# Scores and maxima of an attention as four matmuls of 32 columns each

## The chip, the cores and the metric

The kernel runs on one core of a Trainium2 chip. The metric is the device time of one execution in microseconds (us); lower is better. The engines are TensorE (PE, matmuls; its weight loads are listed as PEld), VectorE (DVE), ScalarE (ACT), GpSimd (POOL) and SyncE (SP, which issues most DMAs).

## The reference

The layer takes x of 4 x 1024 tokens with 256 features, normalises each token, and adds to x the sum of an attention and of a mixture of experts, both made from the normalised tokens. The attention has 16 heads of 16 features; queries and keys are sums of two projections, one of them turned by position:

```python
query = qt_c + qt_r
key = kt_c + kt_r
attn = jnp.einsum('bhqd,bhkd->bhqk', query, key) / scale
attn = jax.nn.softmax(attn, axis=-1)
out = jnp.einsum('bhqk,bhkd->bhqd', attn, value)
```

The mixture takes 512 tokens for each of eight experts by the gate's scores, and runs two layers with a gelu between them for each expert. The change touches the attention alone.

## The kernel before

**Stages.** The first part (to about 197 us of the profiled execution) loads and normalises x, makes queries, keys and values, and sorts out which token goes to which expert. The second (to about 458 us) runs the eight experts, and in their shadow already computes the maxima of the first attention group. The third, to the end, is the attention: 4 rows (`b`, one for each batch), in each 4 groups of 4 heads (`g`), in each 16 passes of a loop over `p` (`attend_row`, L1353). Rows 0 and 3 are written out, rows 1 and 2 are one loop of the hardware, in which the values that waits compare with are computed in registers.

**Number format.** A query or key of 16 features in f32 is kept as six parts in bf16, so that a product over 96 rows (`KROWS`) gives the f32 score; three more rows (`AUG` = 99) subtract the maximum of the query's row of scores. Values and the exponentials are f32, and the profile lists one f32 matmul as two instructions.

**What one pass over p issues on TensorE**, in this order:

- at `i` = 0 and `i` = 2 what the side stream has for that slot (`side_use`, L1251). Mostly this is a maximum for one of the next two groups: two matmuls of 96 rows, 128 queries as weights and 512 keys each as the moving operand (L1259), into the two PSUM banks from 4 or from 6, which VectorE then reduces to one maximum a query (L946). Some slots hold other work instead or ahead of it: "neg" turns the maxima (L1261), "norm" turns four tiles of results (L1265), "turn" eight (L1269), and "out" is the last projection of half a row (L1274);
- four scores, one for each head `i`: 99 rows, 128 keys as weights, 512 queries as moving operand (L1382), each into one of three PSUM banks in turn. ScalarE takes its exp into SBUF (L745). A score waits until the exp of the score three before it is done, as that had the same bank;
- the four values of the pass before (`values`, L1340): weights of 17 columns (16 features and a one, which gives the sum of the exponentials), moving operand the exponentials, 128 rows and 512 columns. Head `j` writes to the partitions from 32 `j` of one bank, that is, the four run in the four column groups of the array:

```python
ins = mm(PS[LO * j:LO * j + VW, PVB, :], Vg[:, g % 2, kt, j, :], expP[:, p % RING * PAIRS_KT + i // G4, j, :],
         start=kt == 0, stop=kt == KT - 1)
```

In a group the side stream has 33 entries for 32 slots, so the last slot holds two. An entry waits on TensorE until VectorE has done with the entry two before it, and where the entry ahead of it is its source, or where it is the first of a group, with all before it.

**Before the attention.** The first group's maxima run among the matmuls of the experts by a line of their own (L1296); those for the head start of the second group, seven and one "neg", run in `side_use` among the matmuls of the last expert (`lead_uses`, by L1319).

**Other work in column groups.** The gate's logits (L1080) and the first head's projections (L1172) are f32 matmuls of 32 columns of weights and 512 moving columns, four for four column groups of one bank. L1236 counts tokens with 256 matmuls of 32 by 32, all in the first column group.

**What sets the order.** It is written out by hand: each engine runs its own list, and semaphores hold the lists together. A matmul that waits stops the matmuls behind it.

Of the kernel before, what the change touches and what calls it, by code (L numbers as in the profile page):

```python
# [14 lines left out]
P = 128  # L15
# [25 lines left out]
AUG = KROWS + 3  # L41
BISECT = 26
LO, HI = 32, 16
# [61 lines left out]
def side_stream(g, first, last):  # L105

    seq = [] if last and g == NG - 1 else [("max", n, 1) for n in range(AHEAD, MAXES)] + [("neg",)]
    if not (last and g >= NG - 2):
        seq = seq[:-1] + [("max", 0, 2), ("max", 1, 2)] + seq[-1:] + [("max", n, 2) for n in range(2, AHEAD)]
    extra = {}  # L110
    if not (first and g == 0):
        extra[6] = ("norm", 1)
    extra[22] = ("norm", 0)
    if g == 0 and not first:
        extra |= {9: ("turn", 0), 13: ("out", 0), 18: ("turn", 1), 26: ("out", 1)}
    if last and g == NG - 1:
        extra |= {25: ("turn", 0), 29: ("out", 0)}
    out = []
    pace = max(1.0, len(seq) / SLOTS)
    at = 0  # L120
    for slot in range(SLOTS):
        upto = min(len(seq), int(pace * (slot + 1) + 1e-6))
        out.append(([extra[slot]] if slot in extra else []) + seq[at:upto])
        at = upto
    assert at == len(seq)
    return out
# [6 lines left out]
def program(nc, x, folds, wo, cols, bo, gate, fc1, b1, fc2, b2, const,  # L133
            acc, table, qk, out):
    ctx = ExitStack()
    with ctx:
# [3 lines left out]
        def sem(name):  # L140
            return ctx.enter_context(nc.semaphore(name))
# [65 lines left out]
        at = [0]  # L207
# [73 lines left out]
        qkb = [qkbuf[:, n, :, :, :] for n in range(2)]  # L281
# [3 lines left out]
        PS = ctx.enter_context(nc.psum_tensor("PS", [P, 8, 512], F32))  # L285
# [9 lines left out]
        s = {n: sem(n) for n in names}  # L295
# [11 lines left out]
        def score_bank(g, tile):  # L307
            return SCORES[(g * TILES + tile) % 3]
# [5 lines left out]
        def side_base(b):  # L314

            if isinstance(b, int):
                return LEAD if b == 0 else LEAD + U_FIRST + (b - 1) * U_MID
            return b * U_MID + (LEAD + U_FIRST - U_MID)
# [3 lines left out]
        def side_bank(first, k):  # L322

            return SIDE[(k if first else U_FIRST + k) % 2]

        def flat_stream(g, first, last):
            return [u for p in side_stream(g, first, last) for u in p]

        def before_group(g, first, last):

            return sum(uses(first, last)[:g])
# [724 lines left out]
        def _(pe):  # L1056
            pe.sem_inc(s["o_ready"], 1)
            mm = nc.tensor.matmul
# [87 lines left out]
            def third(k):  # L1146
                half_third(2 * k)
                half_third(2 * k + 1)
# [84 lines left out]
            for e in range(E):  # L1233
                pe.wait_ge(s["hi_done_oh"], 1 + e // (E // 2))
                for t in range(NT):
                    last = mm(PS[0:LO, 2, e * 2 * HI:(e + 1) * 2 * HI], oh_lo[:, :, t, e], oh_hi[:, :, :, t, e].rearrange("p w l -> p (w l)"),  # L1236
                              start=t == 0, stop=t == NT - 1)
# [4 lines left out]
            for q in range(4):  # L1242
                last = mm(PS[LO * q:LO * (q + 1), 2, 0:E * 4], ident[0:LO, 0:LO], token[0:LO, :, 4 * q:4 * q + 4],
                          start=True, stop=True)
# [3 lines left out]
            for k in range(12, THIRDS):  # L1248
                third(k)

            def side_use(u, count, bank, g, n, done):  # L1251


                pe.wait_ge(s["side_done"], done)
                if u[0] == "max":
                    q, k = (qkb[(g + u[2]) % NG][0:KROWS, o, :, :] for o in range(2))
                    j, qt = divmod(u[1], QT)
                    for half in range(2):
                        ins = mm(PS[:, bank + half, :], q[:, j, qt * P:(qt + 1) * P], k[:, j, half * 512:(half + 1) * 512], start=True, stop=True)  # L1259
                elif u[0] == "neg":  # L1260
                    ins = nc.tensor.transpose(PS[0:G4 * QT, bank, 0:P], nmax[:, (g + 1) % 2, :], ident)  # L1261
                elif u[0] == "norm":
                    pe.wait_ge(s["pv_done"], 2 * n + 1 if u[1] == 0 else 2 * n)
                    for t in range(4):
                        ins = nc.tensor.transpose(PS[:, bank, t * P:(t + 1) * P], pvs[:, u[1], t * P:(t + 1) * P], ident)  # L1265
                elif u[0] == "turn":
                    for kb in range(KB):
                        for t in range(4):
                            ins = nc.tensor.transpose(PS[:, bank + kb, t * P:(t + 1) * P], O[:, u[1] * 4 + t, kb * P:(kb + 1) * P], ident)  # L1269
                else:  # L1270
                    for t in range(4):
                        q0 = (u[1] * 4 + t) * P
                        for kb in range(KB):
                            ins = mm(PS[:, bank + t // 2, t % 2 * D:(t % 2 + 1) * D], OT[:, kb, q0:q0 + P], w_o[:, kb, :], start=kb == 0, stop=kb == KB - 1)  # L1274
                ins.then_inc(s["side_ready"], 1)
# [64 lines left out]
            def values(g, n, p, first):  # L1340

                pe.wait_ge(s["exp_done"], n * TILES + (p + 1) * PTILES)
                if p == 0:
                    pe.wait_ge(s["vg_done"], n + 1)
                if p % HALF_P == 0 and not (first and p == 0):
                    pe.wait_ge(s["pv_done"], 2 * n + p // HALF_P)
                for i in range(PTILES):
                    kt, j = p % HALF_P * PAIRS_KT + i // G4, i % G4
                    ins = mm(PS[LO * j:LO * j + VW, PVB, :], Vg[:, g % 2, kt, j, :], expP[:, p % RING * PAIRS_KT + i // G4, j, :],  # L1349
                             start=kt == 0, stop=kt == KT - 1)  # L1350
                ins.then_inc(s["pv_ready"], 1)

            def attend_row(b, first, last):  # L1353
                for g in range(NG):
                    n = b * NG + g
                    k = before_group(g, first, last)
                    stream = side_stream(g, first, last)
                    flat = [None] + flat_stream(g, first, last)
                    at = 0
                    pe.wait_ge(s["aug_in"], n * 48 + 48)  # L1360
                    if not (last and g >= NG - 2):
                        pe.wait_ge(s[f"qk_in{(g + 2) % NG}"], (b + (g + 2) // NG) * 192 + 192)
                    for p in range(PAIRS_G):
                        for i in range(PTILES):
                            tile = p * PTILES + i
                            number = n * TILES + tile
                            kt, j, half = p % HALF_P * PAIRS_KT + i // G4, i % G4, p // HALF_P
                            for slot in [p * len(BEFORE_TILE) + m for m, at_tile in enumerate(BEFORE_TILE) if at_tile == i]:
                                for u in stream[slot]:
                                    if first and k == 0:  # L1370
                                        pe.wait_ge(s["o_done"], E + 1)
                                    use = side_base(b) + k
                                    source = {"neg": ("max", MAXES - 1, 1), "turn": ("norm", u[-1]), "out": ("turn", u[-1])}.get(u[0])
                                    side_use(u, use, side_bank(first, k), g, n, use if flat[at] == source else use - 1)
                                    k += 1
                                    at += 1
                            if g == 0 and tile == 0:
                                if not first:
                                    pe.wait_ge(s["exp_done"], number)
                            elif not (first and g == 0 and tile < 3):  # L1380
                                pe.wait_ge(s["exp_done"], number - 2)
                            mm(PS[:, score_bank(g, tile), :], qkb[g][0:AUG, 1, j, kt * P:(kt + 1) * P],  # L1382
                               qkb[g][0:AUG, 0, j, half * 512:(half + 1) * 512], start=True, stop=True).then_inc(s["sc_ready"], 1)
                        if p > 0:
                            values(g, n, p - 1, first and g == 0)
                        elif not (first and g == 0):
                            values((g - 1) % NG, n - 1, PAIRS_G - 1, False)

            attend_row(0, True, False)
            with pe.Fori(1, B - 1) as b:  # L1390
                attend_row(b, False, False)
            attend_row(B - 1, False, True)
            values(NG - 1, B * NG - 1, PAIRS_G - 1, False)
            for k, u in enumerate(tail_uses):
                side_use(u, TAIL + k, SIDE[k % 2], 0, B * NG, TAIL + k)
# [47 lines left out]
```

## Time and profile before

| | |
|---|---|
| three timed executions | 1270.43, 1273.65, 1276.57 us; median 1273.65 |
| profiled execution | 1271.1 us, of which the span of its instructions is 1269.3 us |
| TensorE busy | 1178.1 us (93%), 6098 matmuls and as many weight loads |
| VectorE busy | 825.0 us (65%) |
| ScalarE busy | 681.4 us (54%) |
| GpSimd busy | 183.6 us (14%) |
| mean granted clock of TensorE | 0.974 of full speed |

Busy time is the union of the instructions of an engine. Matmuls are pipelined: a matmul of 512 bf16 columns is listed with some 380 ns, and another starts 216 ns later, so rates are read from starts. In the rows below "x2" is a merged run of like instructions, whose time goes from the first start to the last end. "L1259" is the line of the kernel; "96\*128 96x512" are rows and columns of the weights and the moving operand. What stands in brackets is the time that the engine was idle before the row, and what ended it; "issue" is a wait for nothing that the profile shows. The granted clock is a share of 2.4 GHz.

### The profile page before, as it was taken

Reading aid. Unit: us, or ns where it says so; the run is one execution under the profiler, and the core shown is the slowest. Engines: PE = TensorE matmul, PEld = TensorE weight load, DVE = VectorE, ACT = ScalarE, POOL = GpSimd, SP = SyncE. Lnnn points to the kernel's source line nnn. Section 1 sums busy time; section 2 is a strip of 40 time slices with the busy share of each in tenths; the row PEclk is TensorE's granted clock in tenths of the full one; section 3 lists DMA queues with packets and bytes.
Section 4 is the critical chain, followed back from the end, with each engine's and each line's share of the span. In section 5 each row is a group of like instructions: output and inputs, shape, how many; then the busy total and the mean of one; then the engine's idle time right before and its main releaser. Section 6 shows DMA issues by size and latency. Waiting matters only on the chain.

```text
span 1269.3 us, 17560 instructions
## 1 busy us (share of the span) xinstructions
PE 1178.1 (93%) x6098; PEld 503.7 (40%) x6098; DVE 825.0 (65%) x1165; ACT 681.4 (54%) x1252; POOL 183.6 (14%) x132
## 2 busy tenths in 40 slices
PE   4998957999999999999999999989999999999987
PEld 4753623666666642222234323223332233422213
DVE  6479534333333368888887888877788888788701
ACT  3665122111111236767765677766577776577784
POOL 2215241344443210001000001000001000001000
PEclk9998787999999989999999999999999999999999
DMA  9264185377733110340330413311124113011000
GB/s 319 76 135 140 48 237 153 105 154 154 154 105 104 17 18 8 44 84 2 50 51 1 85 22 64 52 23 31 29 57 84 28 25 51 1 35 34 2 1 34
DMA packets 76139, 89.44 MB, mean 70 GB/s; under 512 B 13840, under 2 KB 60432, under 8 KB 75920
## 3 DMA queue, kind: packets, MB, share of 16 engines
q1 hardware_dynamic: 69904, 79.71, 28.1%
q0 software_dynamic: 6144, 8.56, 3.5%
q8 instruction: 53, 0.87, 0.3%
q14 instruction: 38, 0.31, 0.1%
HBM read 58.32 MB, written 29.52 MB: 69 GB/s over the span
## 4 chain that ended last, share of the span: by engine, by line
PE 76%; DVE 9%; issue 4%; POOL 4%; DMA 3%; ACT 3%; SPq 2%; DVEq 0%; ACTq 0%; POOLq 0%
PE PS L1349 19%; PE PS L1259 17%; PE PS L1382 16%; PE PS L1324 7%; PE PS L1308 3%; DVE marks L946 3%; POOL acc L583 2%; PE PS L1274 2%; PE PS L1159 2%; PE PS L1141 2%; PE PS L1265 1%; ACT expP L745 1%; DVE arena L989 1%; PE PS L1236 1%; DMA arena<-table,idx 1%
## 5 line engine op out<-in xcount | busy, mean ns | idle before, releaser
L946 DVE TENSOR_REDUCE marks<-PS 128x1 f32<-128x1024 f32 x512 | 605.1, 1219 | 188.3 <-PE PS L1259 108.4
L745 ACT ACTIVATE expP<-PS 128x512 f32<-128x512 f32 x1024 | 532.2, 602 | 263.4 <-PE PS L1382 260.4
L1349 PE MATMUL PS<-expP,Vg 128*17 128x512 f32 x2048 | 269.7, 599 | 0.1
L1382 PE MATMUL PS<-arena 99*128 99x512 bf16 x512 | 155.3, 380 | 6.8 <-ACT expP L745 6.2
L1259 PE MATMUL PS<-arena 96*128 96x512 bf16 x512 | 153.7, 381 | 5.9 <-DVE marks L946 5.9
L1382 PE MATMUL PS<-qkbuf 99*128 99x512 bf16 x512 | 157.6, 385 | 0.9 <-ACT expP L745 0.6
L1259 PE MATMUL PS<-qkbuf 96*128 96x512 bf16 x448 | 136.9, 387 | 12.1 <-DVE marks L946 4.6
L718 ACT ACTIVATE arena<-PS,arena 128x512 f32<-128x512 f32 x64 | 43.9, 687 | 188.0 <-PE PS L1308 188.0
L1308 PE MATMUL PS<-arena,expP 128*128 128x512 f32 x256 | 122.3, 600 | 1.6 <-DVE arena L996 1.6
L1324 PE MATMUL PS<-expP,arena 128*128 128x256 f32 x512 | 114.2, 379 | 0.0
L533 POOL COPY Vg<-V 128x544 f32 (+1 forms) x16 | 10.7, 710 | 644.4 <-PE PS L1349 644.4
L1324 PEld LDWEIGHTS PS<-expP,arena 128*128 128x128 f32 x512 | 96.6, 190 | 16.1 <-issue 2.7
L1259 PEld LDWEIGHTS PS<-arena 96*128 96x128 bf16 x512 | 39.0, 97 | 135.6 <-issue 74.6
L1382 PEld LDWEIGHTS PS<-arena 99*128 99x128 bf16 x512 | 48.3, 97 | 104.4 <-ACT expP L745 61.8
L1382 PEld LDWEIGHTS PS<-qkbuf 99*128 99x128 bf16 x512 | 50.3, 98 | 84.5 <-ACT expP L745 35.7
L1259 PEld LDWEIGHTS PS<-qkbuf 96*128 96x128 bf16 x448 | 34.5, 98 | 123.9 <-issue 63.6
L583 POOL DMA_INDIRECT acc<-arena,idx x32 | 50.2, 1570 | 172.2 <-DVE arena L1018 164.9
L1308 PEld LDWEIGHTS PS<-arena,expP 128*128 128x128 f32 x256 | 48.9, 192 | 50.3 <-issue 42.3
L1349 PEld LDWEIGHTS PS<-expP,Vg 128*17 128x17 f32 x2048 | 33.9, 95 | 68.4 <-issue 59.7
L1015 DVE TENSOR_TENSOR arena<-PS,arena 128x1024 f32<-128x1024 f32 x8 | 9.8, 1223 | 62.5 <-PE PS L1324 62.5
L648 ACT ACTIVATE arena<-PS,bias 128x512 bf16<-128x512 f32 x32 | 20.1, 682 | 55.8 <-PE PS L1141 43.6
L507 POOL TENSOR_TENSOR arena<-arena 128x1024 bf16<-128x1024 f32 x16 | 34.3, 2147 | 92.3 <-ACT arena L654 92.2
(161 smaller groups left out, 823.5 us busy)
## 6 DMA issues: line engine op xcount, KB each, us to landing
expP<-fc SPq DMA_DIRECT2D x16, 1024.0 KB
qkbuf<-qk SPq DMA_DIRECT2D x96, 128.0 KB, 6.1
arena<-qk SPq DMA_DIRECT2D x96, 128.0 KB, 5.3
qk<-arena SPq DMA_DIRECT2D x16, 384.0 KB, 3.6
qk<-arena SPq DMA_DIRECT2D x16, 336.0 KB, 3.0
qkbuf<-x SPq DMA_DIRECT2D x8, 512.0 KB, 8.7
table<-qkbuf SPq DMA_DIRECT2D x8, 512.0 KB, 10.6
acc<-expP SPq DMA_DIRECT2D x8, 512.0 KB, 3.1
```

The costliest lines, as they stand in the source:

```text
L507: nc.gpsimd.tensor_tensor(out=parts[:, c % 2, o, :, 2, :], in0=rest[:, c % 2, o, :, :], in1=parts[:, c % 2, o, :, 1, :], op=ALU.subtract). ...
L583: nc.gpsimd.indirect_dma_start(acc, bass.IndirectOffsetOnAxis(ap=idx[:, e, sl:sl + 1], axis=0), res[:, cc, sl, :], None, compute_op=ALU.ad ...
L718: nc.scalar.activation(hT[:, f // 4, f % 4, :], PS[:, 2 + f % 2, :], ACT.Gelu_apprx_tanh, bias=b1_s[:, cc, f:f + 1]).then_inc(s["hT_done"], 1)
L745: nc.scalar.activation(expP[:, p % RING * PAIRS_KT + i // G4, i % G4, :], PS[:, score_bank(g, tile), :], ACT.Exp, scale=SCALE).then_inc(s[ ...
L946: return nc.vector.tensor_reduce(nmax[:, which, n], PS[:, bank:bank + 2, :].rearrange("p b k -> p (b k)"), AX.X, ALU.max, negate=True)
L1141: last = mm(PS[:, third_bank(k) + eo, :], (w_q, w_k)[o][:, kb, eo * P:(eo + 1) * P], xnT[:, kb, c * CH:(c + 1) * CH], start=kb == 0, stop= ...
L1159: last = mm(PS[:, third_bank(c) + t // 2, (t % 2) * D:(t % 2 + 1) * D], xnT[:, k, n * P:(n + 1) * P], w_v[:, k, :], start=k == 0, stop=k = ...
L1259: ins = mm(PS[:, bank + half, :], q[:, j, qt * P:(qt + 1) * P], k[:, j, half * 512:(half + 1) * 512], start=True, stop=True)
L1308: last = mm(PS[:, 2 + f % 2, :], fc1_s[cc][:, k, f * P:(f + 1) * P], yT[:, k, :], start=k == 0, stop=k == KB - 1)
L1324: last = mm(PS[:, 4 + sl // 2, sl % 2 * D:(sl % 2 + 1) * D], hT[:, f // 4, f % 4, sl * P:(sl + 1) * P], fc2_s[cc][:, f, :], start=f == 0, ...
L1349: ins = mm(PS[LO * j:LO * j + VW, PVB, :], Vg[:, g % 2, kt, j, :], expP[:, p % RING * PAIRS_KT + i // G4, j, :], start=kt == 0, stop=kt == ...
L1382: mm(PS[:, score_bank(g, tile), :], qkb[g][0:AUG, 1, j, kt * P:(kt + 1) * P], qkb[g][0:AUG, 0, j, half * 512:(half + 1) * 512], start=True ...
```

## The change

A helper, `by_quarters`, issues a product as four: for each quarter `q` the weights are 32 of the 128 columns, the moving operand is the same, and the output goes to the partitions from 32 `q` of the same bank. The maxima in `side_use` and the scores in `attend_row` go through it; the semaphore is raised by the last quarter. Rows, banks, waits and the order of the products stay, as do L1296, the turns, the outputs and the values.

```diff
+            def by_quarters(bank, rows, at, moving):
+
+                for q in range(4):
+                    ins = mm(PS[LO * q:LO * (q + 1), bank, :], rows[:, at + LO * q:at + LO * (q + 1)], moving, start=True, stop=True)
+                return ins
+
             def side_use(u, count, bank, g, n, done):
...
                     for half in range(2):
-                        ins = mm(PS[:, bank + half, :], q[:, j, qt * P:(qt + 1) * P], k[:, j, half * 512:(half + 1) * 512], start=True, stop=True)
+                        ins = by_quarters(bank + half, q[:, j, :], qt * P, k[:, j, half * 512:(half + 1) * 512])
...
-                            mm(PS[:, score_bank(g, tile), :], qkb[g][0:AUG, 1, j, kt * P:(kt + 1) * P],
-                               qkb[g][0:AUG, 0, j, half * 512:(half + 1) * 512], start=True, stop=True).then_inc(s["sc_ready"], 1)
+                            by_quarters(score_bank(g, tile), qkb[g][0:AUG, 1, j, :], kt * P,
+                                        qkb[g][0:AUG, 0, j, half * 512:(half + 1) * 512]).then_inc(s["sc_ready"], 1)
```

## Rows read from the trace of the kernel before

**Rows 1.** The page's chain that ended last: shares of the span by line.

```profile
PE PS L1349 19%; PE PS L1259 17%; PE PS L1382 16%; PE PS L1324 7%; PE PS L1308 3%; DVE marks L946 3%; POOL acc L583 2%; PE PS L1274 2%; PE PS L1159 2%; PE PS L1141 2%; PE PS L1265 1%; ACT expP L745 1%; DVE arena L989 1%; PE PS L1236 1%; DMA arena<-table,idx 1%
```

**Rows 2.** The page's groups: busy us, mean ns of one | idle before.

```profile
L946 DVE TENSOR_REDUCE marks<-PS 128x1 f32<-128x1024 f32 x512 | 605.1, 1219 | 188.3 <-PE PS L1259 108.4
...
L1349 PE MATMUL PS<-expP,Vg 128*17 128x512 f32 x2048 | 269.7, 599 | 0.1
```

**Rows 3.** Timeline, TensorE, a step outside the loop: start us, us, engine, line, tiles.

```profile
615.95 0.60 PE L1259 MATMUL PS<-qkbuf 96*128 96x512 bf16 x2
...
616.82 0.59 PE L1259 MATMUL PS<-qkbuf 96*128 96x512 bf16 x2
...
617.84 1.05 PE L1349 MATMUL PS<-expP,Vg 128*17 128x512 f32 x8
618.82 0.60 PE L1259 MATMUL PS<-qkbuf 96*128 96x512 bf16 x2
```

**Rows 4.** Timeline, weight loads of the same step, in brackets the idle before.

```profile
617.51 0.10 PEld L1382 LDWEIGHTS PS<-arena 99*128 99x128 bf16 x1 [0.38 <-ACT expP L745]
617.84 0.13 PEld L1349 LDWEIGHTS PS<-expP,Vg 128*17 128x17 f32 x8 [0.23 <-issue]
```

**Rows 5.** Timeline, weight loads of the first heads, two sets.

```profile
127.97 0.13 PEld L1172 LDWEIGHTS PS<-arena,w_h 128*32 128x32 f32 x4 [0.30 <-issue]
...
128.40 0.13 PEld L1172 LDWEIGHTS PS<-arena,w_h 128*32 128x32 f32 x4 [0.30 <-issue]
```

**Rows 6.** Timeline, TensorE, two sets of values in the loop.

```profile
686.15 1.05 PE L1349 MATMUL PS<-expP,Vg 128*17 128x512 f32 x8
...
688.97 1.05 PE L1349 MATMUL PS<-expP,Vg 128*17 128x512 f32 x8
```

**Rows 7.** Timeline, TensorE, gate's logits and the matmul behind them.

```profile
34.28 1.03 PE L1080 MATMUL PS<-arena,w_gate 128*32 128x512 f32 x8
35.24 0.70 PE L1159 MATMUL PS<-w_v,arena 128*128 128x256 f32 x2
```

**Rows 8.** Timeline, TensorE, f32 and bf16 on the whole array.

```profile
434.74 0.38 PE L1296 MATMUL PS<-qkbuf 96*128 96x512 bf16 x1
434.96 1.88 PE L1308 MATMUL PS<-arena,expP 128*128 128x512 f32 x4
...
442.78 0.27 PE L1261 MATMUL PS<-consts,marks 128*32 128x128 f32 x1
442.89 0.81 PE L1324 MATMUL PS<-expP,arena 128*128 128x256 f32 x3
```

**Rows 9.** The chain in order of time: start us, us, what.

```profile
133.92 14.85 PE PS L1236 x256
```

**Rows 10.** Windows: stretch, us, busy us by engine (instructions), clock, DMA.

```profile
133.90:148.70 14.80, 14.78 (x256) 14.73 (x257) 9.37 (x12) 1.06 (x1) 2.14 (x1) 0.57 0.18 52
127.08:131.85 4.77, 4.77 (x49) 1.46 (x48) 4.77 (x18) 1.26 (x2) 2.73 (x2) 1.00 0.24 61
```

**Rows 11.** Timeline, VectorE and ScalarE in a step.

```profile
633.80 2.35 DVE L946 TENSOR_REDUCE marks<-PS 128x1 f32<-128x1024 f32 x2 [0.47 <-PE PS L1259]
...
634.07 2.06 ACT L745 ACTIVATE expP<-PS 128x512 f32<-128x512 f32 x4 [0.82 <-PE PS L1382]
```

**Rows 12.** Timeline, all engines, the step with three maxima.

```profile
600.33 3.48 DVE L946 TENSOR_REDUCE marks<-PS 128x1 f32<-128x1024 f32 x3 [0.52 <-PE PS L1259]
...
603.96 0.38 PE L1259 MATMUL PS<-qkbuf 96*128 96x512 bf16 x1 [0.33 <-DVE marks L946]
```

**Rows 13.** Timeline, TensorE, a step behind transposes of the sums.

```profile
661.66 0.60 PE L1382 MATMUL PS<-qkbuf 99*128 99x512 bf16 x2
662.20 0.60 PE L1259 MATMUL PS<-qkbuf 96*128 96x512 bf16 x2
```

**Rows 14.** Timeline, TensorE, the last group, without maxima.

```profile
1223.18 1.05 PE L1349 MATMUL PS<-expP,Vg 128*17 128x512 f32 x8
...
1225.63 1.05 PE L1349 MATMUL PS<-expP,Vg 128*17 128x512 f32 x8
```

## The prediction

> **What bounds the kernel now.** I read the chain of waits first: TensorE holds 76% of it, and the lines of the attention, values (L1349), maxima (L1259) and scores (L1382), 52% [rows 1]. So the change sits on the path. The groups of instructions say less there than they seem to: the values show 0.1 us idle before them [rows 2], but the ends of matmuls are modelled, so lost time is not seen as idle. I therefore went to the timeline of TensorE and read starts only.
>
> I call one pass of the loop over p a step; there are 256 (4 rows of attention, 4 groups, 16 steps). A step issues max, score, score, max, score, score (each "max" two matmuls, so eight matmuls of 512 columns in all) and then the four values, which stand as eight matmuls, since each f32 product is two instructions. Outside the loop one step takes 618.82 - 615.95 = 2.87 us [rows 3]. Its parts:
> - Four of the eight products go from 615.95 to 616.82 [rows 3], 0.217 us each; eight are 1.73 us.
> - The last score loads at 617.51, after 0.38 us in which loads waited for ScalarE's exp [rows 4]. Eight products from 615.95 would have put it at 615.95 + 7 x 0.216 = 617.46: it is some 0.05 us late.
> - The values start at 617.84 [rows 3], 0.33 us after that load, where a product takes 0.216: a gap of 0.11 us.
> - Four matmuls in the four column groups take 0.43 us together: the first heads, of the same form (32 columns of weights, 512 moving, f32), load their sets at 127.97 and 128.40 [rows 5]. Two such sets for the values are 0.86 us. The next maximum starts 618.82 - 617.84 = 0.98 us after them [rows 3]: a gap of 0.12 us.
>
> 1.73 + 0.05 + 0.11 + 0.86 + 0.12 = 2.87. In the loop rows the exp is early enough and the step is 688.97 - 686.15 = 2.82 us [rows 6]. So 0.23 us of every step is lost going into column groups and out again.
>
> Is it the column groups, or the change between bf16 and f32? The gate's logits are f32 in column groups, and the f32 matmul on the whole array behind them starts at 35.24; their eight listed matmuls start at 34.28 and are two sets, which end streaming at 35.14 [rows 7]. The gap of 0.10 us is there without a change of type. And bf16 to f32 on the whole array goes without one: 434.74 to 434.96 is one product [rows 8]. So the gap belongs to the change of shape.
>
> **The change, part by part.** (a) Every product of L1259 and L1382 becomes four, each with 32 columns of weights, for the four column groups, with the same moving operand. What does such a product of four cost? No row shows bf16 with 512 moving columns in this form. Lower bound: a quarter streams 512 columns like the whole product, 0.216 us, and the four share the array as in [rows 5], where the four loads span 0.13 us, one being 0.110 long, so quarters follow each other by 0.007 us. Upper bound: no sharing, 4 x 0.216 = 0.86 us. I take 0.216, with the last quarter 0.02 us late, since in [rows 5] sets follow each other by exactly the time of one of their matmuls, and those of the values do inside the step.
>
> Loads: each product has four loads in place of one. In [rows 5] the loads of a set start while the set before streams in the same groups and lie fully beside it. The Trainium skill, in "TensorE: Matmul & The Clock Gate", Part 3 ("The mechanism"), says otherwise: a weight load overlaps a running matmul only when its row group differs, and here all quarters use all rows. By that rule every load would be paid, and the change would lose; the trace disagrees, and I keep it as a rival.
>
> The same page of the Trainium skill, under "Measured speedup vs the span model", gives 3.07-fold for four packed matmuls, not 4-fold; by that figure a product would be some 0.28 us and the kernel near 1340, an estimate. Sets 0.43 us apart in [rows 5] speak for four.
>
> (b) Issue. A step has 40 pairs of load and matmul in place of 16. The densest stream of pairs in the trace, 256 with 32 moving columns, takes 14.85 us [rows 9], 0.058 us a pair, and that at a granted clock of 0.57, against 1.00 for the first heads [rows 10]. 40 x 0.058 = 2.32 us, under the 2.59 us of streaming in a step. So issue hides, with 0.27 us to spare.
>
> (c) The gaps of 0.11 and 0.12 us go wherever values are preceded and followed by maxima or scores. The new sum is 8 x 0.216 + 0.86 = 2.59 us. What is late next is the wait of the last score for the exp of the first one, three banks back: the first score starts at 616.39 (one product pair before 616.82), the last loads at 617.51, 1.12 us later; with the late quarter 1.14. So outside the loop the step is 0.43 (first max) + 1.14 + 0.22 + 0.86 = 2.65 us, saving 0.22; in the loop rows it is 2.59 to 2.60, saving 0.22 too. VectorE's two reductions take 2.35 us and ScalarE's four exps 2.06 us of a step [rows 11], so neither becomes the bound of an ordinary step, though VectorE has only 0.25 left.
>
> (d) Where it saves less:
> - 14 groups have a step with three maxima. The next step's first maximum waits for all three reductions: reductions from 600.33 for 3.48 us, next maximum at 603.96 after 0.33 us of idle [rows 12]. That stretch is VectorE's and stays: 14 steps save nothing.
> - 31 steps begin with four transposes of the sums, on the whole array. They gain a change behind them (0.10 us), but there the second maximum comes 0.54 us after the scores began, where two scores need 0.43, waiting for VectorE [rows 13], which hides it. I take 0.20.
> - 14 steps hold the turns and outputs of a row of attention, whole-array work among products: nothing counted.
> - 15 steps hold the turn of the maxima (L1261), on the whole array too: 442.78 to 442.89 with no gap [rows 8]. It takes the place of a product twice as long or more, and the wait for the exp hides its two changes.
> - The last group has no maxima; its step is 1225.63 - 1223.18 = 2.45 us [rows 14], first score to last by the exp, then the values with both gaps. It saves 0.22 as well.
>
> Sum: 256 - 14 - 14 - 31 = 197 steps x 0.22 = 43.3; 31 x 0.20 = 6.2; together 49.5 us.
>
> (e) Added: seven maxima of the first group run between the last expert's matmuls, which stay on the whole array: two changes each, 7 x 0.21 = 1.5 us.
>
> Net 48 us from the profiled execution's 1271.1 us (span 1269.3 and 1.8 around it): 1223. The median of the runs shown is 2.55 us above that execution, so the forecast in its terms is 1273.65 - 48, rounded to **1225 us**.
>
> **Rivals.**
> 1. *Loads are paid.* If a quarter's load isn't made under the product before it, every product waits. Place: each of the eight products; price from [rows 9], where a load and matmul pair with almost no streaming is 0.058 us at the clock of 0.57, so 0.029 to 0.058. It decides at 0.22 / 8 = 0.028 us a product. At 0.058: 0.46 - 0.22 = 0.24 us x 242 steps = 58 us slower, 1332. For it: the values' loads don't start under the score before them, but with the values, at 617.84 [rows 4]. Against: [rows 5]. Chance 0.07.
> 2. *The quarters share the array badly* in bf16, by port or by bank, as all four read the same moving operand. It decides at the same 0.028 us a product. Two at a time, 0.43 us a product, is 8 x 0.216 - 0.22 = 1.5 us a step, some 1640; no sharing is 8 x 0.64 - 0.22 = 4.9 us a step, over 2400. Against: [rows 5], though those four read different addresses. Chance 0.06.
> 3. *Quarters start 0.058 us apart*, at the rate of [rows 9], not 0.007. Streaming hides it, but the last quarter is 0.17 us late and so is its exp: 0.46 + 1.12 + 0.17 + 0.23 + 0.86 = 2.84 outside the loop, 0.03 saved; some 8 us in all, 1266. For issue so slow: nothing at full clock. Chance 0.06.
> 4. *The gap is the type's*, so it stays: 1274 plus nothing. Against: [rows 7, 8]. Chance 0.03.
> 5. *Half the gain*: VectorE's 0.25 us of slack goes in handing over, and its reductions pace part of the steps: 0.10 us a step kept, about 1248. Chance 0.12.
>
> **How the numbers follow.** The forecast has the remaining 0.66. Its own range is 1212 (all 256 steps save 0.24) to 1240. To 1268 the range takes in the rivals 5 and 3; left out are 1, 2, 4: 0.16. I put the range at 1208 to 1268. A measurement of this kernel tells 0.5%, 6.4 us, from no change: faster than 1267.3 are the forecast, rival 5 and about half of 3, 0.81; within it the rest of 3 and rival 4, with the cheap end of rival 1, 0.08; slower 0.11.
>
> **What would show it.** Right: in the timeline a step of about 2.6 us, quarters of a product starting within 0.03 us, values starting 0.22 us after the last score, the next maximum 0.86 us after the values; the groups with L1259 and L1382 at four times the count; VectorE's share of an ordinary step near 90%. Wrong: products more than 0.24 us apart (rivals 1, 2), a last quarter 0.1 us or more behind the first (rival 3), 0.33 and 0.98 us still there (rival 4), or idle time before L1259 put down to VectorE in ordinary steps (rival 5).

## The result, and the profile after

The median fell from 1272.5 us (1270.43 to 1276.57) to 1236.89 us (1234.91 to 1242.66), four executions each: a ratio of 0.972 (0.968 to 0.977), 35.6 us faster. The forecast was 48 us faster, 1225: the sign and the main mechanism came, a quarter of the gain did not. The profiled execution took 1234.9 us with a span of 1233.1, so the two traces stand 36.2 us apart.

The chain of the changed kernel by line, to be read against [rows 1]. Line 1254 is the helper, which now holds scores and maxima together:

```profile
PE PS L1254 34%; PE PS L1355 17%; PE PS L1330 8%; PE PS L1314 4%; DVE marks L946 3%; PE PS L1280 2%; POOL acc L583 2%; PE PS L1159 2%; PE PS L1141 2%; PE PS L1271 2%; DVE arena L989 1%; ACT expP L745 1%; PE PS L1236 1%; DMA arena<-table,idx 1%; POOL arena L542 1%
```

The same work held 33% before (17 and 16) of a longer span, and the values 19%, now 17%. Where a gap is charged differs between the two chains, so the time must again be read from starts. The groups of the page (busy us, mean ns, idle before):

```profile
L946 DVE TENSOR_REDUCE marks<-PS 128x1 f32<-128x1024 f32 x512 | 604.8, 1219 | 157.5 <-PE PS L1302 79.4
...
L1254 PE MATMUL PS<-arena 96*32 96x512 bf16 (+1 forms) x4096 | 291.9, 380 | 15.9 <-ACT expP L745 7.7
L1254 PE MATMUL PS<-qkbuf 99*32 99x512 bf16 (+1 forms) x3840 | 277.6, 383 | 11.5 <-DVE marks L946 5.3
L1355 PE MATMUL PS<-expP,Vg 128*17 128x512 f32 x2048 | 267.7, 594 | 0.2 <-ACT expP L745 0.2
```

A quarter is listed with the same 380 ns as a whole product, and VectorE's reductions with their 1219 ns of [rows 2]: no instruction got shorter. What got shorter lies between them. TensorE's timeline of a step outside the loop, the counterpart of [rows 3], and, behind the first dots, one in the loop, of [rows 6]:

```profile
586.02 1.03 PE L1355 MATMUL PS<-expP,Vg 128*17 128x512 f32 x8
586.88 1.04 PE L1254 MATMUL PS<-arena 96*32 96x512 bf16 x16
587.75 0.61 PE L1254 MATMUL PS<-qkbuf 96*32 96x512 bf16 x8
588.18 0.68 PE L1254 MATMUL PS<-arena 99*32 99x512 bf16 x8
588.69 1.03 PE L1355 MATMUL PS<-expP,Vg 128*17 128x512 f32 x8
...
716.46 1.03 PE L1355 MATMUL PS<-expP,Vg 128*17 128x512 f32 x8
717.33 0.61 PE L1254 MATMUL PS<-arena 96*32 96x512 bf16 x8
717.76 0.61 PE L1254 MATMUL PS<-qkbuf 99*32 99x512 bf16 x8
...
719.08 1.03 PE L1355 MATMUL PS<-expP,Vg 128*17 128x512 f32 x8
```

Two products (x8) stand 717.76 - 717.33 = 0.43 us apart, as two whole ones did. The next maximum starts 586.88 - 586.02 = 0.86 us behind the values, where it took 0.98. The step is 588.69 - 586.02 = 2.67 us outside the loop and 719.08 - 716.46 = 2.62 in it.

And the weight loads at the end of the first of these steps, against [rows 4]:

```profile
588.46 0.10 PEld L1254 LDWEIGHTS PS<-arena 99*32 99x32 bf16 x4 [0.39 <-ACT expP L745]
588.48 0.32 PEld L1355 LDWEIGHTS PS<-expP,Vg 128*17 128x17 f32 x8
```

The last score loads at 588.46 after its wait for the exp, the values' loads begin at 588.48, under that score, and the values run at 588.69: 0.23 us behind the score's load, where it was 0.33.

Steps by kind, from values to values in the two traces (us):

| kind of step | before | after |
|---|---|---|
| ordinary, outside the loop / in it | 2.88 / 2.82 | 2.67 / 2.61 |
| behind the transposes of the sums, outside / in the loop | 3.42 / 3.42 | 3.37 / 3.31 |
| three maxima, outside the loop, and the step behind it | 3.88 + 3.26 | 3.68 + 3.29 |
| last group | 2.44 | 2.24 |
| seven long ordinary steps, at the start of a group or near it | none | 2.7 to 4.0 |

The long steps were not in the forecast. The seven lost 4.4 us against the ordinary steps about them, and two steps with whole-array work at the start of the second row another 0.5 (3.62 for 3.31, 3.95 for 3.73): 4.9 us in all. One of them, in the third group of the first row:

```profile
562.44 1.03 PE L1355 MATMUL PS<-expP,Vg 128*17 128x512 f32 x8
563.30 1.69 PE L1254 MATMUL PS<-arena 96*32 96x512 bf16 x27
566.25 0.61 PE L1254 MATMUL PS<-arena 99*32 99x512 bf16 x5 [1.26 <-issue]
566.48 1.03 PE L1355 MATMUL PS<-expP,Vg 128*17 128x512 f32 x7
```

TensorE stops behind the 27th of 32 matmuls, that is in the middle of a product: three quarters of a score are out and the fourth comes 1.26 us later. No quarter carries a wait of its own, and the idle time is put down to "issue". The step takes 4.04 us. The 27 matmuls ahead of the stop keep their pace, 0.216 us a product. At two of the other long steps the timeline names ScalarE's exp, but the exp that the score waits for had ended 1.3 and 0.7 us before TensorE went on. The windows about it, in the columns of [rows 10]:

```profile
553.00:558.00 5.00, 5.00 (x83) 1.93 (x76) 4.42 (x5) 4.59 (x9) 0.64 (x1) 1.00 1.09 132
558.00:563.00 5.00, 5.00 (x76) 1.79 (x72) 4.51 (x6) 3.50 (x7) 0.00 (x0) 1.00 1.05 128
563.00:568.00 5.00, 3.74 (x62) 1.48 (x53) 3.06 (x3) 2.80 (x6) 0.00 (x0) 1.00 0.85 215
```

The clock is at its full level; the column behind it is the busy share of the DMA engines: for the ten microseconds before the stop all 16 are taken (1.09 and 1.05 of them), by the next row's queries and keys (12 loads of 128 KB) and by 1 MB of the output so far (`load_base`). The queue of instructions tells what could stand behind them:

```profile
q8 instruction: 99, 1.62, 0.6%
```

It was 53 packets before. The kernel went from 17,560 to 29,464 instructions, and 46 packets more, of 16 KB each, are one for 259 of the added instructions: I read a packet as the next block of them. In the attention one comes about every 8.5 us in the trace's records, where it was about every 22; at this stop one is on record at 546.5 and the next at 563.2 us, twice the usual distance.

### The profile page after: what moved, and what is told of

It is laid out like the page before. It is cut to its first block, busy times and chain, and to the rows that moved or that the text cites. A ratio compares the mean times of both kernels' runs of the same rounds, so it can differ in the third digit from the quotient of the medians.

```text
span 1233.1 us, 29464 instructions
## 1 busy us (share of the span) xinstructions
PE 1140.3 (92%) x12050; PEld 540.2 (44%) x12050; DVE 824.8 (67%) x1165; ACT 680.1 (55%) x1252; POOL 183.8 (15%) x132
## 4 chain that ended last, share of the span: by engine, by line
PE 75%; DVE 9%; issue 4%; POOL 4%; DMA 3%; ACT 3%; SPq 2%; DVEq 0%; ACTq 0%; POOLq 0%
PE PS L1254 34%; PE PS L1355 17%; PE PS L1330 8%; PE PS L1314 4%; DVE marks L946 3%; PE PS L1280 2%; POOL acc L583 2%; PE PS L1159 2%; PE PS L1141 2%; PE PS L1271 2%; DVE arena L989 1%; ACT expP L745 1%; PE PS L1236 1%; DMA arena<-table,idx 1%; POOL arena L542 1%
## 5 line engine op out<-in xcount | busy, mean ns | idle before, releaser
L946 DVE TENSOR_REDUCE marks<-PS 128x1 f32<-128x1024 f32 x512 | 604.8, 1219 | 157.5 <-PE PS L1302 79.4
L1254 PE MATMUL PS<-arena 96*32 96x512 bf16 (+1 forms) x4096 | 291.9, 380 | 15.9 <-ACT expP L745 7.7
L1254 PE MATMUL PS<-qkbuf 99*32 99x512 bf16 (+1 forms) x3840 | 277.6, 383 | 11.5 <-DVE marks L946 5.3
L1254 PEld LDWEIGHTS PS<-arena 96*32 96x32 bf16 (+1 forms) x4096 | 103.9, 95 | 218.8 <-ACT expP L745 62.7
L1254 PEld LDWEIGHTS PS<-qkbuf 99*32 99x32 bf16 (+1 forms) x3840 | 97.8, 96 | 188.0 <-issue 43.4
L1355 PEld LDWEIGHTS PS<-expP,Vg 128*17 128x17 f32 x2048 | 57.3, 97 | 30.2 <-issue 2.3
L1141 PE MATMUL PS<-arena,w_q 128*128 128x512 f32 x64 | 34.5, 676 | 14.1 <-DVE arena L819 14.1
L973 DVE RECIPROCAL arena<-PS 128x16 f32<-128x16 f32 x32 | 8.2, 258 | 50.1 <-PE PS L1271 50.1
L819 DVE SCALAR_TENSOR_TENSOR arena<-PS,bias,arena 128x512 f32<-128x512 f32 x32 | 22.4, 746 | 20.9 <-ACT arena L648 20.6
L542 POOL DMA_INDIRECT arena<-table,idx x32 | 31.3, 977 | 8.8 <-issue 8.6
```

The lines of the kernel that those rows point to most:

```text
L542: nc.gpsimd.indirect_dma_start(got[:, cc, sl, :], None, table, bass.IndirectOffsetOnAxis(ap=idx[:, e, sl:sl + 1], axis=0)).then_inc(s[f"go ...
L946: return nc.vector.tensor_reduce(nmax[:, which, n], PS[:, bank:bank + 2, :].rearrange("p b k -> p (b k)"), AX.X, ALU.max, negate=True)
L1141: last = mm(PS[:, third_bank(k) + eo, :], (w_q, w_k)[o][:, kb, eo * P:(eo + 1) * P], xnT[:, kb, c * CH:(c + 1) * CH], start=kb == 0, stop= ...
L1254: ins = mm(PS[LO * q:LO * (q + 1), bank, :], rows[:, at + LO * q:at + LO * (q + 1)], moving, start=True, stop=True)
```

## The experiments

The theory was: the gap of 0.11 us belongs to each change between whole products and products in column groups, quarters cost nothing else, and the long steps are instructions that come late behind bulk loads. The rivals: the gain is some other thing that came with the quarters; half of the change, or fewer and wider quarters, does as well; the long steps are chance, or the loads slow something else. Each ratio below is to the kernel before that ran beside it.

**The changed kernel again**, unchanged, beside three of the others.

> The changed kernel again, as the measure for the others of this chip. 1237 us by all theories. What is looked at in its trace is the place of the long steps: 1.4, 1.0, 0.5 and 0.4 us were lost in four ordinary steps, each right after a group's end. If instruction blocks arrive late behind bulk loads, long steps come again and only in the first third of a group; if they are chance, they lie anywhere.

1239.70 us, ratio 0.975 (0.972 to 0.977). Long steps are back in five of the seven groups, 3.3 to 4.2 us each: they go with the place and are not chance. (Against the ordinary steps, the four losses named ahead of this run were 1.4, 1.2, 0.7 and 0.6 us.)

**Only the scores in quarters**, the maxima whole:

```diff
-                        ins = by_quarters(bank + half, q[:, j, :], qt * P, k[:, j, half * 512:(half + 1) * 512])
+                        ins = mm(PS[:, bank + half, :], q[:, j, qt * P:(qt + 1) * P], k[:, j, half * 512:(half + 1) * 512], start=True, stop=True)
```

> Scores in four quarters, maxima whole as before. Theory (each change between the whole array and column groups costs 0.1 us): an ordinary step then has four changes (values to maximum, maximum to score, score to maximum, maximum to score) where before had two and the changed kernel none, so 0.2 us a step more than before, a step of 3.0 us, over some 240 steps 45 us: about 1317 us. Rival (a product in quarters is cheaper by itself, or the gap belongs to the change of type between bf16 and f32): half the gain of the whole change, about 1255 us.

1307.58 us, ratio 1.027 (1.025 to 1.030): slower than before. A step of it:

```profile
640.34 1.03 PE L1355 MATMUL PS<-expP,Vg 128*17 128x512 f32 x8
641.30 0.60 PE L1265 MATMUL PS<-qkbuf 96*128 96x512 bf16 x2
641.84 0.61 PE L1254 MATMUL PS<-arena 99*32 99x512 bf16 x8
642.38 0.61 PE L1265 MATMUL PS<-qkbuf 96*128 96x512 bf16 x2
642.92 0.62 PE L1254 MATMUL PS<-arena 99*32 99x512 bf16 x8
643.36 1.03 PE L1355 MATMUL PS<-expP,Vg 128*17 128x512 f32 x8
```

From two whole products to quarters is 0.54 us, and from quarters to whole products 0.54, where two products need 0.43; the values follow the last scores by 0.44, with no gap. The step is 643.36 - 640.34 = 3.02 us. The time is 9 us under the expected 1317; among other things, the last group, which has no maxima, gets shorter here too (2.24 us a step).

**Only the maxima in quarters**, the scores whole (the edit is the mirror image):

> Maxima in four quarters, scores whole as before: the other half of the change alone. Theory (each change of the array's shape costs 0.1 us): values to maximum none, maximum to score, score to maximum, maximum to score, score to values, four changes as with the scores alone, so a step near 3.03 us and a time near 1307 us. Rival (the quarters help by themselves): faster than before, about 1255 us.

1323.04 us from a single execution, step 3.04 us. Together with the two kernels it makes a straight line: a step in the loop takes 2.61 us with no change of form (after), 2.82 with two (before), 3.03 to 3.04 with four (either half alone): 0.105 us a change. Of the 13.9 us between this trace and that of the scores alone, 6.5 stand in the steps behind the transposes of the sums (3.74 us, 3.51 there) and 2.7 in the last group (2.44 us a step, 2.24 there), which the expectation had left out.

**Products in halves of 64 columns:**

```diff
-                for q in range(4):
-                    ins = mm(PS[LO * q:LO * (q + 1), bank, :], rows[:, at + LO * q:at + LO * (q + 1)], moving, start=True, stop=True)
+                for q in range(2):
+                    ins = mm(PS[64 * q:64 * (q + 1), bank, :], rows[:, at + 64 * q:at + 64 * (q + 1)], moving, start=True, stop=True)
```

> Every product of maxima and scores as two of 64 columns, the values stay in column groups of 32. Theory (any change of the array's shape costs the gap): the gaps before and after the values stay, steps of 2.82 and 2.87 us, the time of before, 1272 us within 5. Rival (only the whole array against column groups counts, or half as many instructions serve the same end): the time of the changed kernel, 1237 us.

1288.07 us, ratio 1.012 (1.009 to 1.015).

```profile
640.49 1.05 PE L1355 MATMUL PS<-expP,Vg 128*17 128x512 f32 x8
641.47 0.62 PE L1254 MATMUL PS<-qkbuf 96*64 96x512 bf16 x4
...
642.79 0.67 PE L1254 MATMUL PS<-arena 99*64 99x512 bf16 x4
643.40 1.05 PE L1355 MATMUL PS<-expP,Vg 128*17 128x512 f32 x8
```

0.98 us from values to maximum again, as in [rows 3]. So it isn't "column groups or none": halves and quarters are two forms, and going from one to the other costs what whole products cost. Whole products and halves are two forms as well: behind the transposes the first halves come after 0.59 us (571.56 to 572.15), where whole products came after 0.49. The step is 2.91 us here and 2.85 in the loop, 0.03 longer than before. That the kernel is slower than before by 15 us was a miss. In the traces its attention is 11.4 us longer: 5.1 in the ordinary steps, and 3.0 in those with whole-array pieces (the transposes, turns and outputs), which now have a change at both ends.

**The loads spread out.** The 12 loads of a group's start go one by one, each after four more score tiles, instead of all at once:

```diff
-            def load_qk(b, g):
+            def load_qk(b, g, tiles=None):
...
+                        if tiles is not None:
+                            sp.wait_ge(s["sc_ready"], tiles + G4 * (o * 6 + n))
...
-                        sp.wait_ge(s["sc_ready"], (b * NG + g + 1) * TILES)
-                        load_qk(b + 1, g)
+                        load_qk(b + 1, g, (b * NG + g + 1) * TILES)
```

> The changed kernel with the twelve loads of the next row's queries and keys, which all start at a group's end, started one a step over twelve steps. Theory (the 16 KB blocks of instructions, one each 8.5 us now, wait behind these loads, and TensorE runs dry): the long steps go, 4.9 us of the profiled execution, so about 1232 us, and no ordinary step is over 2.7 us. Rival (fetching is too slow by itself, or the long steps are chance): long steps stay and the time is 1237 us.

1236.52 us, ratio 0.971 (0.969 to 0.974), against 0.975 for the changed kernel beside it; the two intervals overlap, so the trace has to tell. In it the long steps at the starts of groups are gone. Three others came, at step 14 of three groups, 3.5 to 4.0 us; they lost 3.5 us, most of what is missing to the expected 1232, and their cause is another one. TensorE, VectorE and GpSimd at the first of them:

```profile
593.58 0.61 PE L1255 MATMUL PS<-qkbuf 96*32 96x512 bf16 x8 [0.70 <-DVE arena L964]
...
591.58 1.63 DVE L963 CAST arena<-arena 32x128 bf16<-32x128 f32 x1
...
588.57 4.56 POOL L590 TENSOR_TENSOR arena<-arena,b_o 128x2048 f32<-128x2048 f32 x1 [31.84 <-DMA arena<-acc]
```

With the loads spread, the 1 MB of the output came 18 to 20 us later, and so did GpSimd's addition of the bias to it. It now lay over the turn of the maxima, and VectorE's cast for that turn, 0.22 us elsewhere, took 1.63 and ended 591.58 + 1.63 = 593.21, 0.08 us behind the end of GpSimd's addition (588.57 + 4.56 = 593.13). At the two other places it took 2.07 and 1.98 us, again to the end of an addition. VectorE's cast and addition just ahead of the first, which read PSUM, took their usual 0.27 and 0.28 us beside GpSimd's. VectorE waited for GpSimd, and TensorE for VectorE. The Trainium skill, "SBUF — State Buffer", section "SBUF: two separate sides", has a rule for this: VectorE, in operations of certain kinds, and GpSimd have one pair of SBUF ports in common, which whoever comes first holds for its whole instruction. The three casts agree with it; that it is this lock, and not another wait between the two engines, no run here shows.

**All loads spread**, the 1 MB in eight parts among them, ahead of the second group's loads:

```diff
-            def load_base(b):
-                sp.dma_start(accb, acc[bass.ds(b * S, S), :].rearrange("(t p) d -> p t d", p=P)).then_inc(s["accb_in"], 16)
+            def load_base(b, t):
+                sp.dma_start(accb[:, t, :], acc[bass.ds(b * S + t * P, P), :]).then_inc(s["accb_in"], 16)
...
+                            if g == 1 and o * 6 + n < QT:
+                                load_base(b - 1, o * 6 + n)
```

> As the spread loads, and the 1 MB load for the output of a row is cut in eight and spread over the same steps of its group. Theory (instruction blocks wait behind bulk loads): the three long steps that had moved with the 1 MB load to the end of the groups 2, 6 and 10 (0.8, 1.4 and 1.3 us) go too; no ordinary step over 2.7 us; 1233 us where the changed kernel on its chip had 1239.7. Rival (other cause): they stay, 1236.5 us.

1234.72 us, ratio 0.968 (0.966 to 0.969). The same place as the long step above, then the two windows about it:

```profile
567.12 1.03 PE L1360 MATMUL PS<-expP,Vg 128*17 128x512 f32 x8
567.98 1.98 PE L1259 MATMUL PS<-arena 96*32 96x512 bf16 x32
569.79 1.03 PE L1360 MATMUL PS<-expP,Vg 128*17 128x512 f32 x8
```
```profile
560.00:565.00 5.00, 5.00 (x75) 1.89 (x68) 4.69 (x4) 4.33 (x9) 0.24 (x1) 1.00 0.32 94
565.00:570.00 5.00, 5.00 (x80) 1.89 (x82) 4.31 (x6) 3.15 (x7) 0.00 (x0) 1.00 0.38 108
```

All 32 matmuls of the step follow each other, 2.67 us, with the DMA engines taken to a third; instructions are some more than in the changed kernel (29,608). No ordinary step of the attention is long in this trace, and no two packets of instructions in the attention are more than 13.8 us apart on record. In the traces with the burst, at each of the six stops of 1.0 us or more within a row, the last two packets are 15.0 to 16.7 us apart.

**The same spreading on the kernel before:**

> The kernel before with the same spread of the loads: a control. Theory (before, TensorE needs a block of instructions only every 23 us, so bulk loads never starve it): no change, 1273 us within 2. Rival (the loads cost time by themselves, through SBUF or PSUM): some 3 to 5 us faster as with the changed kernel.

1275.27 us, ratio 1.000 (0.999 to 1.001). With 0.6 of the instructions the bulk loads cost nothing. The kernels with half the change and the one with halves, which keep the burst at 21,528 to 23,704 instructions, show no such stop within a row either. So the long steps need both, the bulk of loads and the many instructions.

**The maxima one score later**, which gives the exp more time: `BEFORE_TILE = (0, 2)` becomes `(1, 3)`, on the changed kernel.

> The changed kernel with the side stream's work before the second and the fourth score of a step in place of the first and third, so that first and last score have seven products between their starts in place of five. Theory (outside the loop each step loses 0.06 us as the last score waits for the exp of the first): steps of 2.61 us in all rows, some 75 x 0.06 = 4.5 us, and up to 3 us more as the first score of a group no longer stands behind a maximum that waits for VectorE: about 1232 us where the changed kernel had 1239.7. Rival (VectorE's slack is what ends the step): no change, 1239 us.

1233.70 us, ratio 0.967 (0.965 to 0.968), near the expected 1232. The ordinary step is 2.60 us in all rows, so the wait for the exp outside the loop is gone, as expected. But in the profiled execution, the longest of the four with 1238.89 us, long steps cost more: two of 6.9 and 6.8 us, one of 5.2, with single stops of 2.89 and 3.16 us put down to "issue". What was gained in the steps went there in this execution. The first of these stops:

```profile
713.07 1.04 PE L1254 MATMUL PS<-arena 96*32 96x512 bf16 x6 [2.89 <-issue]
713.48 1.48 PE L1254 MATMUL PS<-qkbuf 99*32 99x512 bf16 x8
714.33 1.48 PE L1254 MATMUL PS<-arena 96*32 96x512 bf16 x8
```

Behind it two products take 714.33 - 713.48 = 0.85 us, twice the 0.43 of elsewhere: from 714 to 719 us the granted clock is 0.50, that is 1.2 GHz, so the next step is long too (4.5 us). Behind the stop of 1.26 us shown above, the clock stayed at 1.00.

**Together:** all loads spread, maxima one score later, and the seven maxima among the last expert's matmuls whole again (`if g == NG - 1 and n is None:` ahead of the helper):

> The changed kernel with three things: all loads of the attention spread over steps, the side stream before the second and fourth score, and the seven early maxima among the last expert's matmuls whole again. Worked out: 1234.7 us with the loads spread; the later side stream saved 1.0 us in each of the 8 groups outside the loop and 0.3 in the others where no step was starved, some 10 us; the early maxima 0.31 us each, 1.9 us. If the three add, 1223 us. Rival (with the steps at 2.60 us instruction blocks come late again, as in the run with the later side stream alone, which lost 5 us in each of two steps): 1230 us or more, with long steps in the trace.

1222.81 us, ratio 0.959 (0.957 to 0.961). A step at the place of the long one above in TensorE's timeline (2.60 us), then the place at which time is still lost, where the loop of the hardware jumps back, with a window of it in the columns of [rows 10], and the same jump in the kernel before:

```profile
559.69 1.03 PE L1363 MATMUL PS<-expP,Vg 128*17 128x512 f32 x8
560.55 1.91 PE L1259 MATMUL PS<-arena 99*32 99x512 bf16 x32
562.29 1.03 PE L1363 MATMUL PS<-expP,Vg 128*17 128x512 f32 x8
```
```profile
826.01 1.03 PE L1363 MATMUL PS<-expP,Vg 128*17 128x512 f32 x8
829.99 3.60 PE L1259 MATMUL PS<-qkbuf 99*32 99x512 bf16 x32 [2.94 <-issue]
833.37 1.93 PE L1363 MATMUL PS<-expP,Vg 128*17 128x512 f32 x8
...
837.41 1.03 PE L1363 MATMUL PS<-expP,Vg 128*17 128x512 f32 x8
```
```profile
830.00:833.00 3.00, 3.00 (x32) 1.25 (x36) 1.22 (x1) 1.66 (x3) 0.00 (x0) 0.50 0.05 11
```
```profile
855.76 0.72 PE L1259 MATMUL PS<-qkbuf 96*128 96x512 bf16 x2 [2.85 <-issue]
```

The jump costs a stop of 2.94 us and, behind it, a stretch at a granted clock of 0.50. The change did not bring it: the kernel before stops there for 2.85 us.

**Together, without the loop:** `Fori(1, B - 1)` becomes `range(1, B - 1)` on SyncE, ScalarE, VectorE and TensorE.

> As the kernel with the three things together, with the hardware loop over rows 1 and 2 written out on SyncE, ScalarE, VectorE and TensorE. Theory (the jump back costs TensorE the fetch of its first block: the two steps at that place took 9.8 us where the same two took 5.8 in other rows): 4 us less than the kernel with the three together, 1219 us. Rival (the written-out waits against constants cost more than those against registers, or the long code starves TensorE elsewhere): no gain or a loss.

1218.49 us, ratio 0.955 (0.954 to 0.957), 4.3 below the one with the loop. The same place:

```profile
828.57 1.03 PE L1363 MATMUL PS<-expP,Vg 128*17 128x512 f32 x8
...
831.70 1.03 PE L1363 MATMUL PS<-expP,Vg 128*17 128x512 f32 x8
```

The two steps at the jump took 833.37 - 826.01 = 7.36 and 837.41 - 833.37 = 4.04 us with the loop and take 831.70 - 828.57 = 3.13 and 2.60 here. The loop was written out on four engines at once; no run tells TensorE's jump from those of the others. This is the fastest kernel of the study, 56.5 us under the kernel before that ran beside it.

## Why the prediction was right, and where it was wrong

- **(a) Quarters cost what a whole product costs: right.** Products stand 0.215 to 0.217 us apart, and the quarters of one 3 to 4 ns. Rivals 1, 2 and 3 are out. The four loads of a product run beside the matmuls of the product before, in the same rows: the trace disagrees with the rule of the Trainium skill that was weighed there ("TensorE: Matmul & The Clock Gate", Part 3, "The mechanism").
- **(c) The gaps belong to the change of form and go: right.** 0.33 became 0.23 and 0.98 became 0.86; each half of the change alone adds two more gaps in place of taking two away, so rival 4 is out as well. The exp is what comes next outside the loop, as said: 2.67 where 2.65 was forecast. The saving is 0.21 a step, not 0.22: over 197 steps some 2 us of the shortfall. Rival 5 named VectorE as the keeper of the lost part; no ordinary step has idle time of L1254 put down to VectorE.
- **(b) Issue hides: the step that failed.** I worked with a rate, 40 pairs at 0.058 us, and it holds: 2.61 us a step is reached. What I left out is that instructions have to be fetched. With 1.7 times as many, their blocks are needed more often, and where a burst of loads lies in the way TensorE runs dry: nine long steps, 4.9 us in all. That the burst is needed for it is shown by the runs with the loads spread, and that the count of instructions is, by the control on the kernel before. That it is the fetch is a reading, from the stop inside a product, the "issue" and the distance of the packets; no run measures the fetch by itself. The Trainium skill, "Runtime: NRT & Kernel Launch", section "Instruction fetch mechanics", has instructions streamed in blocks of 256 by a DMA queue, and the cost of passing from block to block mostly hidden. The packets of 16 KB, one for 259 instructions, agree; hidden it was in the kernel before, and not here under bulk loads. The section also says that a jump out of the fetched pages stalls; the jump of the loop, 2.94 us of "issue", agrees.
- **(d) The 31 steps behind the transposes: mis-sized.** I credited 0.20 each, 6.2 us; they gave 2.35. The transposes stand on the whole array. Of the two gaps around the values, the one towards the transposes stays (559.07 to 560.03, 0.96 us), and a new one lies behind them, towards the quarters (560.03 to 560.62, 0.59 us, before 0.49). What goes is VectorE's wait, and it nearly paid for the new gap, as I had seen; but I then counted the old gap as gone. In TensorE's timeline:

```profile
559.07 1.03 PE L1355 MATMUL PS<-expP,Vg 128*17 128x512 f32 x8
560.03 0.66 PE L1271 MATMUL PS<-consts,arena 128*128 128x128 f32 x4
560.62 1.99 PE L1254 MATMUL PS<-arena 96*32 96x512 bf16 x32
```

- **(d) Three maxima: the two steps the other way round.** The step with three maxima was counted as saving nothing and gave 0.20, as the gaps ahead of VectorE's stretch go too. The step behind it was counted with the ordinary 0.22 and got 0.02 to 0.03 longer. The 14 pairs gave 0.17 each, 2.4 us, where the sum had 3.1.
- **(e) Early maxima: 0.31 us each, not 0.21.** Two of them stand 450.60 - 448.13 = 2.47 us apart, 2.16 before. That is 0.7 us more than counted for the seven. Both gaps are there, and a tenth more; the f32 loads of the expert's next matmul, which had lain under a whole product, are the likely cause, not shown.

Of the 11.8 us short, 4.9 are long steps and 3.9 the transposes; the remaining 3.0 are the 0.01 of the ordinary steps, some 2 us, the 0.7 each of the two points above, and small terms of either sign, which I didn't follow one by one.

## What to carry to other kernels

Count the changes of array form in a loop, 0.105 us each here, and put neighbouring products into one form, even at four times the instructions; a change that does only half of it makes it worse. Count also the pieces on the whole array that stand among them, as each gets a change at both ends. Where instructions multiply, look for bursts of loads near them and spread them: an average rate of issue says nothing of the moment at which the next block has to come.

## What the runs showed of the hardware that was not expected

- 128, 64 and 32 columns of weights are three forms: 64 next to 32 has the same gap of 0.12 us as 128 next to 32, and 64 behind 128 one of 0.10.
- TensorE can stop for 1.0 to 3.2 us in the middle of its stream with no wait of its own (1.03, 1.26, 2.89, 3.16 us of "issue" in three traces). Where the loads were spread it did so only at the loop's jump.
- Such a stop can cost more than its length: behind those of 2.89 us (in the burst) and 2.94 us (at the jump) the granted clock was 0.50 for some microseconds, and products stood 0.43 us apart in place of 0.216. Behind that of 1.26 us it stayed at 1.00.
- A cast of VectorE of 0.22 us took 1.63 to 2.07 us beside an addition of GpSimd, until that ended.
- The jump back of the hardware loop cost some 4 us by the medians, the stop and the slower stretch behind it; written out, that time is gone.
